# Bidirectional attention: products with V as four matmuls of 512 columns at every second step

## The diff under test

The products of a key tile are issued once, at the even step, over all 512 columns. The semaphore `pv_done` counts one for a key tile in place of two.

```diff
                 def take_out(u):
-                    act.wait_ge(s["pv_done"], 2 * NQ * (u + 1))
+                    act.wait_ge(s["pv_done"], NQ * (u + 1))
...
                         if k >= 4:
-                            act.wait_ge(s["pv_done"], 2 * ((k - 4) // 2 + 1))
+                            act.wait_ge(s["pv_done"], (k - 4) // 2 + 1)
...
-                def values(u, kt, part):
+                def values(u, kt):
                     b, pr = u // NP_, u % NP_
-                    if kt == 0 and part == 0:
+                    if kt == 0:
                         if u > 0:
                             pe.wait_ge(s["o_taken"], u)
                         if pr == 0:
                             pe.wait_ge(s["prepared"], 3 + b)
-                    if part == 0:
-                        pe.wait_ge(s["exped"], STEPS * u + 2 * kt + 2)
+                    pe.wait_ge(s["exped"], STEPS * u + 2 * kt + 2)
                     for par in range(2):
                         for half in range(2):
                             c = 2 * par + half
-                            ins = pe.matmul(pO[32 * c:32 * c + DH + 1, bass.ts(part, 256)], V1[:, b % 2, kt, 2 * pr + par, :],
-                                            PT[:, (2 * kt + par) % 4, 512 * half + 256 * part:512 * half + 256 * part + 256],
-                                            start=(kt == 0 and part == 0), stop=(kt == NQ - 1), skip_group_check=True)
+                            ins = pe.matmul(pO[32 * c:32 * c + DH + 1, :], V1[:, b % 2, kt, 2 * pr + par, :],
+                                            PT[:, (2 * kt + par) % 4, bass.ts(half, 512)],
+                                            start=(kt == 0), stop=(kt == NQ - 1), skip_group_check=True)
                     ins.then_inc(s["pv_done"], 1)
...
-                        if j >= 2:
-                            values(u, j // 2 - 1, j % 2)
-                        elif u > 0:
-                            values(u - 1, NQ - 1, j)
+                        if j % 2 == 0 and j > 0:
+                            values(u, j // 2 - 1)
+                        elif j == 0 and u > 0:
+                            values(u - 1, NQ - 1)
```

More of the change, by code:

```diff
@@ L2444, in prepare @@
                         if b > 1:
-                            pool.wait_ge(s["pv_done"], 2 * NQ * NP_ * (b - 1))
+                            pool.wait_ge(s["pv_done"], NQ * NP_ * (b - 1))
                         step(values_of(pool, b))
@@ L2710, in _ @@
                                 max_score(g, half)
-                        if j >= 2:
-                            values(u, j // 2 - 1, j % 2)
-                        elif u > 0:
-                            values(u - 1, NQ - 1, j)
+                        if j % 2 == 0 and j > 0:
+                            values(u, j // 2 - 1)
+                        elif j == 0 and u > 0:
+                            values(u - 1, NQ - 1)
                         for key in side[u][j]:
                             turn(key)
-                values(UNITS - 1, NQ - 1, 0)
-                values(UNITS - 1, NQ - 1, 1)
+                values(UNITS - 1, NQ - 1)
                 for key in closing:
```

## What the kernel has to compute

```python
def _L1_attn_b_ref(x, Wqkv, bqkv, Wo, bo, wq, wk):     # x: [4, 1024, 128]
    qkv = x @ Wqkv.T + bqkv
    q, k, v = jnp.split(qkv, 3, axis=-1)               # 16 heads of 8
    ...
    q = _rmsnorm(q, wq)
    k = _rmsnorm(k, wk)
    attn = jnp.einsum('bqhd,bkhd->bhqk', qf, kf)
    attn = jax.nn.softmax(attn, axis=-1)
    z = jnp.einsum('bhqk,bkhd->bqhd', attn, vf).astype(x.dtype)
    z = z.reshape(b, s, d)
    return z @ Wo.T + bo
```

## Where the time went without the edit

| | before |
|---|---|
| median of 3 runs | 3187.12 us (3182.38 to 3190.33) |
| profiled execution | 3187.61 us, span 3185.7 us |
| products with V (L2693), first to last start | 2008.9 to 2709.7 us of the span |
| waits in 2010 to 2710 us: ScalarE's L2507 for scores | 142.4 us |
| waits there: VectorE's L2576 for score tiles | 56.1 us |
| TensorE's granted clock, 2100 to 2200 us | 0.98 |

### One profiled run, no edit

One profiled execution on the slowest core, in us unless ns is written; L12 is line 12 of the kernel. 1 busy time (PEld: TensorE's weight loads), 2 busy tenths in 40 slices (PEclk: granted clock), 3 DMA queues, 4 the chain that ended last, 5 costly groups with the idle time before them and its releaser, 6 DMA issues. The chain is left out here.

```text
span 3185.7 us, 44086 instructions
## 1 busy us (share of the span) xinstructions
PE 2347.5 (74%) x15496; PEld 1123.2 (35%) x15496; DVE 2111.5 (66%) x4121; ACT 1462.6 (46%) x1883; POOL 926.9 (29%) x1096
## 2 busy tenths in 40 slices
PE   6886699999999995673223964799999999321594
PEld 2232344443444433443122741222222222221373
DVE  7998666777777765445850228798998996684123
ACT  6774266565565541122001311677777788210131
POOL 4564110111111100002544433441615200335452
PEclk8998699999999997987556985899999999665797
DMA  4000000000000000000002322122040300001233
GB/s 147 1 1 1 15 1 1 1 1 1 1 1 1 1 1 4 0 0 4 0 27 78 94 92 43 28 45 36 11 67 11 67 15 11 5 0 34 75 100 109
DMA packets 170241, 90.36 MB, mean 28 GB/s; under 512 B 110024, under 2 KB 158672, under 8 KB 170064
## 3 DMA queue, kind: packets, MB, share of 16 engines
q1 hardware_dynamic: 160848, 69.07, 9.3%
q0 software_dynamic: 9216, 18.96, 1.8%
HBM read 32.31 MB, written 30.52 MB: 20 GB/s over the span
## 5 line engine op out<-in xcount | busy, mean ns | idle before, releaser
L2576 DVE TENSOR_REDUCE full_mxh<-full_p 128x1 f32<-128x512 f32 x1024 | 624.3, 682 | 62.1 <-PE full_p L2664 61.3
L2507 ACT ACTIVATE full_PT<-full_p 128x1024 f32<-128x1024 f32 x512 | 524.2, 1024 | 202.6 <-PE full_p L2676 194.6
L2664 PE MATMUL full_p<-full_KT,full_QT 48*128 48x512 bf16 x1024 | 363.7, 401 | 27.8 <-issue 18.9
L1066 DVE TENSOR_TENSOR mqa_sums<-mqa_sums,mqa_pT 128x1024 f32<-128x1024 f32 x224 | 309.0, 1419 | 59.5 <-ACT mqa_pT L976 47.1
L2693 PE MATMUL full_pO<-full_PT,full_V 128*9 128x256 f32 x4096 | 322.4, 387 | 24.9 <-POOLq L2409 15.4
L2676 PE MATMUL full_p<-full_QM,full_KT 64*128 64x512 bf16 x1024 | 314.9, 388 | 19.4 <-DMA full_QM<-full_Q 19.2
L976 ACT ACTIVATE mqa_pT<-mqa_pS 128x1024 f32<-128x1024 f32 x224 | 220.8, 1023 | 178.8 <-PE mqa_pS L1231 134.8
L1231 PE MATMUL mqa_pS<-mqa_qT,mqa_kT 128*128 128x512 f16 x1152 | 278.6, 380 | 0.0
L884 POOL TENSOR_TENSOR mqa_q<-mqa_qn,mqa_q 128x1024 f16<-128x1024 f32 x32 | 76.3, 2385 | 637.3 <-DVE mqa_q L1042 637.3
L1249 PE MATMUL mqa_pO<-mqa_pT,mqa_kv 128*64 128x512 f32 x896 | 217.6, 607 | 0.0
L2091 POOL DMA_INDIRECT rows_out<-moe_y,moe_place x160 | 153.2, 957 | 187.4 <-DVE moe_y L2172 143.5
(11 more groups left out here) (417 smaller groups left out, 3994.5 us busy)
## 6 DMA issues: line engine op xcount, KB each, us to landing
moe_rows<-rows_in SPq DMA_DIRECT2D x16, 645.0 KB, 4.6
moe_W<-in_moe_w SPq DMA_DIRECT2D x32, 256.0 KB, 4.9
moe_G<-rows_out SPq DMA_DIRECT2D x8, 1024.0 KB, 9.8
rows_in<-zeros SPq DMA_DIRECT2D x20, 258.0 KB, 5.7
rows_out<-zeros SPq DMA_DIRECT2D x16, 256.0 KB, 6.3
rows_out<-moe_y,moe_place POOLq DMA_INDIRECT x160
X<-in_x SPq DMA_DIRECT2D x4, 512.0 KB, 6.2
rows_in<-moe_X,moe_slot_in POOLq DMA_INDIRECT x128, 2.3
```

Source lines behind the costliest of these rows:

```text
L1066: dve.tensor_tensor(total, total, exps(g, half), ALU.add).then_inc(s["summed"], 1)
L2507: act.activation(PT[:, j % 4, :], p2[:, 2 * (j % 2):2 * (j % 2) + 2, :].rearrange("p a c -> p (a c)"), ACT.Exp).then_inc(s["exped"], 1)
L2576: dve.tensor_reduce(mxh[:, u % 2, j // 2, 1 - j % 2, half:half + 1], bank_of(key), AX.X, ALU.max)\
L2664: pe.matmul(bank_of(key), QT[rows, b % 2, pr, bass.ts(qt, P)], KT[rows, b % 2, pr, bass.ts(half, 512)], start=True, stop=True).then_inc(s[ ...
```

## Forecast, written ahead of the run

VectorE's 2.44 us per pair was the limit before, a loop of burst, scores and exponential at 2.61 us after. The 0.17 us excess gives 44 us over 256 pairs, 25 kept: 3187 + 25 = 3212 us, between 3180 and 3245.

## On the chip

The edit cost 1.8% of the run time.

The changed kernel takes 3243.65 us (median of 4 runs, 3240.13 to 3249.64), the kernel before 3185.58 us in the runs beside it: a ratio of 1.0178, with a 95% interval of 1.0162 to 1.0195. It is slower by 58 us. The prediction was 3212 us, 25 us slower: the direction was right, the size less than half. TensorE's granted clock at 2100 to 2200 us is 0.97, against 0.98 before, so the clock did not bring the loss.

A forecast was written before the change was run, and what follows sets the result against it.

The forecast's parts named there:

- VectorE sets the pace before: Where the change acts, VectorE's four maxima of 0.61 us bound a pair of steps at 2.44 us, against ScalarE's 2.04.
- The burst of 0.98 us: On TensorE, the fused products of 512 columns should last 0.55 + 0.43 = 0.98 us up to the next score.
- The loss per pair: Round trip of burst, two scores and exponential, 2.61 us, exceeds VectorE's 2.44 by 0.17 us, 44 us over 256 pairs.
- What hides: Pairs where VectorE or a transfer was late already exceed 2.61 us, so only 25 of the 44 us are kept.
- The saving of 0.12 us of TensorE time per pair: Fusing two bursts of products into one removes about 0.12 us of TensorE time per pair, which is not the limit.
- way to the other side: TensorE's own order paces most steps, so its saving returns in full: 31 us less, 3156 us; chance of faster 0.13.

## Afterwards

### Why the direction was right and the size too small

**The main cause.** Fusing puts all products of a key tile (the burst), 0.98 us of TensorE time in place of 0.55, between the exponential that they wait for and the odd step's scores, from which the next such exponential is made. TensorE issues in program order, so the scores cannot pass. Burst, scores, exponential and two hand-offs add to 2.70 us per pair of steps, where VectorE had paced it at 2.39; 0.30 us over 256 pairs are 77 us, of which 58 us show in the median. The Trainium skill ("TensorE: Matmul & The Clock Gate", The mechanism) says that matmuls start and end in program order; the trace agrees, with the first score of the odd step 0.98 us behind the start of the burst in every pair looked at.

**What shows it.** With the fused burst kept whole but issued one step later, behind the odd step's scores, the kernel took 3200.0 us against 3243.7; the kernel before took 3187.1 us beside it. With two bursts of 256 columns both at the even step it took 3244.1 us: the place counts, not the shape. With half of the odd steps' exponential left out it took 3205.6 us, with half of the even steps' 3240.1 us. With VectorE's maxima over half of the columns it took 3225.6 us, and plain pairs stayed at 2.69 us.

**VectorE sets the pace before: right.** With the columns of its maxima halved, the old kernel's pair fell from 2.39 us to 2.27 and the time to 3161.8 us.

**The burst of 0.98 us: right.** It was worked out as 0.55 + 0.43 us, the 0.43 from how much longer records of 512 columns are in another stage (607 ns against 387), and measured 0.98.

**The loss per pair: the step that failed, by its size.** The prediction took the loop of burst, scores and exponential (2.61 us) less VectorE's four maxima (2.44 us): 0.17 us a pair, 44 us in sum. Measured is 2.70 - 2.39 = 0.30 us, 77 us. The loop was put too short and VectorE's time too long. The loop was added up from durations alone and left out its hand-offs, 0.03 us from the scores to ScalarE and 0.06 us back to TensorE: 0.09 us. VectorE's rate was taken as busy time over count, 0.61 us; while it was never starved a maximum cost 2.39 / 4 = 0.60 us, and over four of them that is 0.05 us. The two sides stood only 7% apart in the prediction, so errors of 2 to 3% in each nearly halved their difference.

**What hides: the right amount, by luck.** The prediction took 19 of its 44 us to hide, in pairs that were late anyway, and no row gave that number; 77 - 58 = 19 us did, a quarter and not 43%. The scores' wait for the transposed queries fell from 24.7 to 10.3 us; that a slower stage gives the transfers more time is a reading, and the rest was not traced.

**The saving of 0.12 us of TensorE time per pair: right, and worth nothing.** Two bursts of 0.55 us became one of 0.98, but bursts of 256 columns back to back also take 0.98 us. The prediction's way to the other side, in which TensorE's own order paces most steps and 31 us come back, did not happen.

**The ring of three banks: not foreseen, a smaller part.** Where the loop with ScalarE was taken away, by moving the burst or by halving the odd steps' exponential, the pair ended at 2.48 us, not 2.39. The timeline shows a second loop there, between TensorE and VectorE: the burst of 0.98 us, the first score tile behind it 0.39, hand-off 0.04, its maximum 0.69, hand-off 0.06 to the score tile that reuses the bank, and 0.32 from that tile to the next burst, 2.48 us in sum. The kernel with the burst moved is 12.9 us slower than the old one. In the fused kernel this loop lies under the longer one of 2.70 us: with its maxima over half of the columns its plain pairs did not change. The second loop is read from the timeline and was not tested; neither a fourth bank nor half maxima with the burst moved were tried.

### What to carry to other kernels

When two engines hand work to each other in turn, add up the whole round trip, hand-offs included, and compare it with the busy time of the engine that sets the pace; here 0.12 us of slack per pair was all there was, and a regrouping that gave TensorE less work used it up and added 0.30 us more. Joining small bursts of an in-order engine is free only if no one waits for what stands behind them: put the joined burst behind the work that starts the next round, so that it consumes results one step older. Then look for the next loop: with the burst moved, a loop through the ring of banks shows at 2.48 us in the timeline, and 12.9 us of the loss stayed. Take rates from the distance between starts in a stretch where every operand was there early, not from busy time over count, when the two sides of a comparison are within some per cent.

### What the runs showed of the hardware

- Four float32 matmuls in four groups of 32 output partitions overlap: their eight records of 387 ns lie within 0.62 us. With 256 columns they hold TensorE 0.55 us up to the next score, with 512 columns 0.98 us, and two lots of 256 back to back also 0.98 us. So the surplus of a burst, 2 x 0.55 - 0.98 = 0.12 us, comes where products give way to scores, not with each matmul.
- A maximum over 128 x 512 float32 in PSUM has a record of 0.68 us, but costs 0.60 us in the old kernel's stream, since the records overlap. With the fused burst one step later a maximum costs 0.62 us on average, as one tile of four comes too late for that overlap, and yet 18 maxima stand in one row of the timeline. A timeline without gaps is not proof that an engine sets the pace.
